# Layer norm of four block rows moved from VectorE to ScalarE, and four more matrix pieces split

**Profile.** How to read it: one execution, slowest core, us unless ns; L and a number is a source line. 1 busy time by engine, 2 the same in 40 slices (tenths; PEclk the granted TensorE clock), 3 DMA queues, 4 the chain that set the end, 5 groups by cost and what they waited for, 6 DMA issues and landing times.

```text
span 968.3 us, 12938 instructions
## 1 busy us (share of the span) xinstructions
PE 953.3 (98%) x4148; PEld 751.2 (78%) x4148; DVE 677.0 (70%) x824; ACT 484.0 (50%) x591; POOL 32.7 (3%) x43
## 2 busy tenths in 40 slices
PE   7999999999999999999999999999999999999997
PEld 3466778888887788888777888887788888877786
DVE  5999989998986655555466555455665555478986
ACT  1266666656555444444344444344444344357874
POOL 0111011010110000000000000000000000000000
PEclk9999999999999999999999999999999999999999
DMA  8998989887675566765766665665656764769992
GB/s 338 408 372 312 340 313 352 284 321 248 231 237 162 171 207 211 264 245 174 240 202 211 242 218 167 234 230 182 210 189 227 265 220 143 268 216 328 399 392 97
DMA packets 105200, 243.81 MB, mean 252 GB/s; under 512 B 42288, under 2 KB 46640, under 8 KB 105136
## 3 DMA queue, kind: packets, MB, share of 16 engines
q1 hardware_dynamic: 97632, 226.86, 66.5%
q0 software_dynamic: 3520, 14.16, 4.1%
q10 hardware_dynamic: 3984, 1.97, 0.7%
HBM read 236.91 MB, written 2.10 MB: 247 GB/s over the span
## 4 chain that ended last, share of the span: by engine, by line
PE 95%; DMA 2%; DVE 1%; ACT 1%; SPq 0%; issue 0%; DVEq 0%; ACTq 0%
PE p_cur L819 17%; PE p_cur L821 17%; PE p_cur L820 17%; PE p_next L819 10%; PE p_next L821 10%; PE p_next L820 10%; PE p_cur L804 5%; PE p_cur L831 3%; DMA raw<-a_pieces 2%; PE p_turn L875 1%; PE p_first L886 1%; PE p_rows L841 1%; PE p_deg L852 1%; ACT a_hi L419 1%; DVE a_lo L561 0%
## 5 line engine op out<-in xcount | busy, mean ns | idle before, releaser
L561 DVE TENSOR_TENSOR a_lo<-raw,a_hi 128x1024 fp32r<-128x1024 f32 x377 | 456.8, 1234 | 203.3 <-ACT a_hi L419 196.9
L419 ACT ACTIVATE a_hi<-raw 128x1024 fp32r<-128x1024 f32 x377 | 386.3, 1053 | 279.0 <-PE p_next L821 258.2
L819 PE MATMUL p_cur<-a_hi,v_hi 128*128 128x512 f32 x740 | 306.5, 414 | 0.3 <-issue 0.2
L821 PE MATMUL p_cur<-a_hi,v_lo 128*128 128x512 f32 x740 | 288.9, 390 | 0.0
L820 PE MATMUL p_cur<-a_lo,v_hi 128*128 128x512 f32 x740 | 288.3, 390 | 0.0
L819 PE MATMUL p_next<-a_hi,v_hi 128*128 128x512 f32 x448 | 177.8, 397 | 0.1
L821 PE MATMUL p_next<-a_hi,v_lo 128*128 128x512 f32 x448 | 174.6, 390 | 0.0
L820 PE MATMUL p_next<-a_lo,v_hi 128*128 128x512 f32 x448 | 174.4, 389 | 0.0
L819 PEld LDWEIGHTS p_cur<-a_hi,v_hi 128*128 128x128 f32 x740 | 139.0, 188 | 37.5 <-issue 10.8
L820 PEld LDWEIGHTS p_cur<-a_lo,v_hi 128*128 128x128 f32 x740 | 139.1, 188 | 36.4 <-issue 9.4
L821 PEld LDWEIGHTS p_cur<-a_hi,v_lo 128*128 128x128 f32 x740 | 138.8, 188 | 29.7
(11 more groups left out here) (109 smaller groups left out, 342.9 us busy)
## 6 DMA issues: line engine op xcount, KB each, us to landing
raw<-a_pieces SPq DMA_DIRECT2D x416, 512.0 KB, 5.4
nodes<-a_nodes POOLq DMA_DIRECT2D x12, 512.0 KB, 5.4
nodes<-a_nodes POOLq DMA_DIRECT2D x8, 640.0 KB, 7.8
nat<-nat SPq DMA_DIRECT2D x240, 16.0 KB, 1.9
yt<-x_nat SPq DMA_DIRECT2D x8, 256.0 KB, 9.1
vt<-x_t SPq DMA_DIRECT2D x8, 256.0 KB, 6.6
out<-nat ACTq DMA_DIRECT2D x7, 256.0 KB, 8.8
nodes<-a_nodes POOLq DMA_DIRECT2D x4, 384.0 KB, 6.0
```

The lines of the kernel that those rows point to most:

```text
L419: nc.scalar.activation(a_hi[:, slot(i), :], raw[:, i % RAW_SLOTS, :], ACT.Copy).then_inc(hi_ready, 1)
L561: nc.vector.tensor_tensor(a_lo[:, slot(i), :], raw[:, i % RAW_SLOTS, :], a_hi[:, slot(i), :].bitcast(F32), ALU.subtract).then_inc(lo_ready, 1)
L819: nc.tensor.matmul(bank[:], vh, hi, start=starts and t == 0, stop=False)
L821: ins = nc.tensor.matmul(bank[:], vl, hi, start=False, stop=ends and t == PT - 1)
```

**Starting point.**

| | before |
|---|---|
| median of three runs | 969.88 us |
| the profiled execution, its own time | 970.48 us |
| its span in the trace | 968.3 us |
| TensorE busy | 953.3 us (98%) |
| VectorE busy | 677.0 us (70%) |
| ScalarE busy | 484.0 us (50%) |
| granted TensorE clock | 0.999 |
| read from HBM | 236.91 MB |

**Computes.**

```python
# x: 4096 x 128, adj: 4096 x 4096, both fp32
A = a * adj + (1 - a) * I                     # _L0_gnn_ref
deg = A.sum(axis=1)
h = where(deg == 0, 0, 1 / deg)[:, None] * A @ x
h = relu(h @ W.T + b)
x = layernorm(x + h)                          # (x - mean) / sqrt(var + 1e-5), over the 128 columns
T0, T1 = x, adj @ x                           # _L1_gnn_ref, K = 5
Tk = 2 * (adj @ Tk-1) - Tk-2                  # k = 2, 3, 4
x = layernorm(x + sum_k coeff[k] * Tk @ theta[k])
```

**Change tried.** For block rows g = 1 to 4 of the first sweep (rows 2 to 5), ScalarE multiplies the projected rows by the inverse degrees, reading the PSUM. VectorE adds the bias in one operation over all four tiles and does relu and residual as before. ScalarE then sums each tile's columns with its accumulator, scales the sums to the negative mean, sums the squared deviations with the accumulator again and takes the root with a scale of 1/128; VectorE's statistics are left out. These rows get a list of stages of their own, in which the projection stands one place earlier, the reciprocal later, and the turn and the first operand earlier. MORE_SPLIT makes four direct pieces split ones: one in g = 2, one in g = 3, two in g = 4.

```diff
@@ -36,7 +36,9 @@
 
 
 BY_NODE = [0, 3, 4, 5, 5, 4, 4, 2]
-MORE_SPLIT = [0, 0, 2, 1, 1, 2, 0, 0]
+MORE_SPLIT = [0, 0, 3, 2, 3, 2, 0, 0]
+
+NORM_BY_ACT = [1, 2, 3, 4]
 COEFF = [float(2.0 / K * np.exp(-TAU * np.cos(np.pi * (k + 0.5) / K))) for k in range(K)]
 
 
@@ -141,6 +143,8 @@
             g = pc["g"]
             if pc["s"] == 0:
                 stages = CLOSING_FIRST if g == 0 else CLOSING_LAST if g == NB - 1 else CLOSING[0]
+                if g in NORM_BY_ACT:
+                    stages = CLOSING_ACT
             elif g == len(steps) - 1:
                 stages = [(0, "tail")]
             elif by_queue(g):
@@ -168,6 +172,7 @@
 ]
 
 
+CLOSING_ACT = [(0, "deg"), (3, "w"), (6, "dev"), (10, "rstd"), (10, "norm"), (14, "turn"), (17, "first")]
 CLOSING_FIRST = [(0, "deg"), (4, "w"), (6, "dev"), (7, "rstd"), (9, "norm"), (12, "turn"), (14, "first")]
 CLOSING_LAST = [(0, "deg"), (1, "w"), (1, "dev"), (1, "rstd"), (1, "norm"), (4, "turn"), (5, "first")]
 
@@ -247,6 +252,7 @@
         std = sb("std", [P, MT])
         rstd = sb("rstd", [P, MT])
         shift = sb("shift", [P, MT])
+        row_sum = sb("row_sum", [P, 3, MT])
 
         p_cur = [ps(f"p_cur{q}", [P, BLK]) for q in range(2)]
         p_next = [ps(f"p_next{q}", [P, BLK]) for q in range(2)]
@@ -276,6 +282,8 @@
         w_done, deg_done, pre_ready, var_ready, std_ready, rstd_ready, nat_ready = (
             sem("w_done"), sem("deg_done"), sem("pre_ready"), sem("var_ready"), sem("std_ready"), sem("rstd_ready"), sem("nat_ready"))
         inv_ready = sem("inv_ready")
+        rows_scaled, rows_summed, mean_ready, squares_summed = (
+            sem("rows_scaled"), sem("rows_summed"), sem("mean_ready"), sem("squares_summed"))
         turned, vt_copied = sem("turned"), sem("vt_copied")
         v_hi_ready, v_lo_ready = sem("v_hi_ready"), sem("v_lo_ready")
         first_done = sem("first_done")
@@ -418,8 +426,39 @@
                     act.wait_ge(piece_used, released[split[pc["at"] - SPLIT_SLOTS]])
                 nc.scalar.activation(a_hi[:, slot(i), :], raw[:, i % RAW_SLOTS, :], ACT.Copy).then_inc(hi_ready, 1)
 
+            def scale_rows(g):
+
+                k = NORM_BY_ACT.index(g)
+                act.wait_ge(w_done, g + 1)
+                act.wait_ge(inv_ready, g + 1)
+                act.wait_ge(nat_ready, MT * g)
+                if g >= 2:
+                    act.wait_ge(turned, turned_due[g - 2])
+                for t in range(MT):
+                    nc.scalar.activation(nat[:, g % 2, t4(t)], p_rows[:, t4(t)], ACT.Copy,
+                                         scale=deg[:, 3, t:t + 1]).then_inc(rows_scaled, 1)
+
+            def deviation_by_sums(g):
+
+                k, rows = NORM_BY_ACT.index(g), nat[:, g % 2, :]
+
+                act.wait_ge(pre_ready, g + 1)
+                for t in range(MT):
+                    nc.scalar.activation(zt[:, t4(t)], rows[:, t4(t)], ACT.Copy,
+                                         accum_out=row_sum[:, 0, t:t + 1]).then_inc(rows_summed, 1)
+                act.wait_ge(rows_summed, MT * (k + 1))
+                if g >= 1:
+                    act.wait_ge(rstd_ready, g)
+                nc.scalar.activation(row_sum[:, 1, :], row_sum[:, 0, :], ACT.Copy, scale=-1.0 / P).then_inc(mean_ready, 1)
+                act.wait_ge(mean_ready, k + 1)
+                for t in range(MT):
+                    nc.scalar.activation(zt[:, t4(t)], rows[:, t4(t)], ACT.Square, bias=row_sum[:, 1, t:t + 1],
+                                         accum_out=row_sum[:, 2, t:t + 1]).then_inc(squares_summed, 1)
+                act.wait_ge(squares_summed, MT * (k + 1))
+                nc.scalar.activation(std[:], row_sum[:, 2, :], ACT.Sqrt, bias=eps[:], scale=1.0 / P).then_inc(std_ready, 1)
+
             def deviation(q):
-                act.wait_ge(var_ready, q + 1)
+                act.wait_ge(var_ready, q + 1 - sum(1 for g in NORM_BY_ACT if g < q))
                 if q == 0:
                     act.wait_ge(eps_ready, 1)
                 else:
@@ -496,6 +535,10 @@
                 q = ln_index(g)
                 if kind == "tail":
                     finish(g)
+                elif kind == "w" and g in NORM_BY_ACT:
+                    scale_rows(g)
+                elif kind == "dev" and g in NORM_BY_ACT:
+                    deviation_by_sums(g)
                 elif kind == "dev":
                     deviation(q)
                 elif kind == "norm" and s == 0:
@@ -626,6 +669,13 @@
 
                 n = steps[g]["n"]
                 rows = nat[:, g % 2, :]
+                if g in NORM_BY_ACT:
+                    dve.wait_ge(rows_scaled, MT * (NORM_BY_ACT.index(g) + 1))
+                    by_tile = rows.rearrange("p (t f) -> p t f", t=MT)
+                    link(nc.vector.tensor_tensor(by_tile, by_tile, bb[:].unsqueeze(1).to_broadcast([P, MT, P]), ALU.add))
+                    nc.vector.scalar_tensor_tensor(out=rows, in0=rows, scalar=0.0, in1=yt[:, col(n)], op0=ALU.max,
+                                                   op1=ALU.add).then_inc(pre_ready, 1)
+                    return
                 dve.wait_ge(w_done, g + 1)
                 dve.wait_ge(inv_ready, g + 1)
                 if g == 0:
@@ -648,8 +698,11 @@
                 if q >= 1:
                     dve.wait_ge(nat_ready, MT * q)
                 link(nc.vector.reciprocal(rstd[:], std[:]))
-                nc.vector.scalar_tensor_tensor(out=shift[:], in0=mv[:, :, 0], scalar=-1.0, in1=rstd[:], op0=ALU.mult,
-                                               op1=ALU.mult).then_inc(rstd_ready, 1)
+                if q in NORM_BY_ACT:
+                    nc.vector.tensor_tensor(shift[:], row_sum[:, 1, :], rstd[:], ALU.mult).then_inc(rstd_ready, 1)
+                else:
+                    nc.vector.scalar_tensor_tensor(out=shift[:], in0=mv[:, :, 0], scalar=-1.0, in1=rstd[:], op0=ALU.mult,
+                                                   op1=ALU.mult).then_inc(rstd_ready, 1)
 
             def split_v_lo(g):
                 s, n = steps[g]["s"], steps[g]["n"]
```

**Predicted.** TensorE was taken to bound the kernel where the change acts, its chain of waits running through matmuls alone. The sum was 969.9 - 1.4 (shorter products) + 0.9 (new waits) = 969.4 us, range 966.8 to 974.5.

**Outcome.** The kernel needs nearly the same time, 0.30% more.

The changed kernel takes 973.27 us (972.13 to 977.28) against 970.10 before, a ratio of 1.0030 with a 95% interval of 1.0022 to 1.0038. It was forecast at 969.4 us, a little faster; it is slower.

What follows compares the result with a forecast made beforehand.

Steps and rivals of the forecast that it cites:

- The work bound: Rows 2 to 5: TensorE busy 140.7 of 141 us, VectorE 134.3, ScalarE 90.7; other engines' savings count only through TensorE.
- totals: Rows 2 to 5, off the path: VectorE ends 4.6 us lighter; ScalarE gains 34.6 us, making 125 of 141.
- The term of the sum that failed: TensorE in rows 2 to 5: at most about 1 us of new waits expected, entered in the sum as +0.9.
- The step under it: Projection to turn: some 11.5 us of work fits where matmuls before left 16.2 us in the fifth row.
- The other term: TensorE's matmuls: four pieces moved from fp32 (1.72 us) to split (1.38 us) save 4 x 0.34 = 1.4 us.
- The strongest way to the other side: ScalarE late in each of four rows, TensorE waiting 1 to 2 us each time: 974.5 us; slower overall had chance 0.25.
- The forecast had 0.67 for either: ScalarE's eight accumulating passes per row: 0.48 + 0.19 us each with the accumulator read, 5.3 us per row.

**Why the prediction was wrong.**

**What the change cost, and the main cause.** The kernel went from 970.10 to 973.27 us, 1.0030 (1.0022 to 1.0038). The cause is the four more split pieces. With the norm moved and the four pieces left direct the kernel took 970.17 us, 0.9991 of before, and TensorE had no idle time between 67 and 208 us. With the four pieces split and nothing else it took 0.19% more than before. With the norm moved and four direct pieces split where they stood, no other piece's kind touched, it took 0.15% more than before, so 0.24% more than with the norm alone. In the two profiled executions the stretch from the second to the sixth block row's degrees, where the change acts, grew by 2.2 us (142.19 to 144.41). TensorE's products got 1.4 us shorter there, so its waits grew by 3.6 us. These executions are 1.9 us apart and the medians 3.2; no trace shows what makes up the rest.

**The move of the norm is not without a part.** The ratios of the two halves alone make 1.0010 together, and the whole change has 1.0030, 0.0020 more; an estimate from the three intervals puts that at give or take 0.0016. The traces show why that can be: the moved norm and its list of stages take slack, that is the time for which the normalised rows lie ready before TensorE turns them. It costs nothing as long as some is left. From the end of ScalarE's normalisation to the start of the turn, one profiled execution each:

| closing of block row | 2 | 3 | 4 | 5 |
|---|---|---|---|---|
| before, us of slack | 6.0 | 3.5 | 3.2 | 2.3 |
| norm moved, the pieces direct | 1.0 | 1.8 | 2.1 | 0.7 |
| changed kernel | 0.1, waited for | 0.1, waited for | 0.5 | 0.1, waited for |

**The work bound was read rightly, the slack was not.** That TensorE is busy for 140.7 of 141 us is true and says that nothing else can make it faster. It does not say how much later the other engines may come. That was answered by totals (VectorE 4.6 us lighter, ScalarE at 125 of 141), and totals were no guide: VectorE did get lighter (134.3 to 127.8 us of 141), ScalarE was busy for 107.3, less than forecast, and TensorE waited all the same.

**The term of the sum that failed** is "at most about 1 us of new waits on TensorE". It was 3.6 us. The step under it was that some 11.5 us of work from the projection to the turn fit where the matmuls leave 16.2. In the changed kernel 15.5 us passed in the fourth row's closing (140.51 to 156.01), since the short operations stand in program order behind pieces: the root was ready at 149.5 and VectorE came to its reciprocal at 153.95. The other term held: a direct piece steps at 1.72 us and six split products at 0.23 each, so 1.4 us for four pieces. By the Trainium skill, "FP8 and Floating Point Precision", section "TensorE Precision Notes", a true fp32 product is four passes through the array. With three products in place of four passes an estimate from that page would be a quarter saved, and the trace gives a fifth (1.38 for 1.72).

**Where the waits are.** They are at hand-offs between engines: before the transposition (three times, 0.52 to 0.81 us, for ScalarE's normalised rows), before the projection (0.75, for VectorE's join), before the first operand (0.57, for ScalarE's copy). One short operation that TensorE needs stands in its engine's program order behind sums and a_lo of pieces. It is seen best with the order of all other pieces kept: VectorE did six operations of 1.14 us between 132.8 and 139.6 us, one of them the a_lo of a piece that had been direct, and only then the 0.7 us join for which TensorE stood 1.9 us. One late hand-off feeds the next, since VectorE waits for the operand that comes out of it (v_lo in the changed kernel at 133.44, with the norm alone moved at 128.83) and is late for its next join (139.72 against 136.05).

The third block row's closing, changed kernel, VectorE. Its wait ends when ScalarE, through with the norm, has made an a_hi; the reciprocal comes at 118.84, after four operations.

```profile
114.29 2.36 DVE L604 TENSOR_TENSOR a_lo<-raw,a_hi 128x1024 fp32r<-128x1024 f32 x2 [1.00 <-issue]
116.57 1.22 DVE L597 TENSOR_TENSOR col_sum<-col_sum,raw 128x1024 f32<-128x1024 f32 x1
117.71 1.22 DVE L604 TENSOR_TENSOR a_lo<-raw,a_hi 128x1024 fp32r<-128x1024 f32 x1
118.84 0.17 DVE L700 RECIPROCAL rstd<-std 128x4 f32<-128x4 f32 x1
```

ScalarE then, idle for 1.89 us before its four passes, and TensorE behind it:

```profile
119.25 1.65 ACT L471 ACTIVATE nat<-nat,shift,rstd 128x128 f32<-128x128 f32 x4 [1.89 <-DVE shift L702]
```

```profile
119.91 0.39 PE L874 MATMUL p_cur<-a_hi,v_lo 128*128 128x512 f32 x1
120.95 0.66 PE L928 MATMUL p_turn<-ident,nat 128*128 128x128 f32 x4 [0.65 <-ACT nat L471]
```

With the norm moved and the four pieces direct, VectorE does three operations there:

```profile
113.29 1.22 DVE L604 TENSOR_TENSOR a_lo<-raw,a_hi 128x1024 fp32r<-128x1024 f32 x1 [1.36 <-issue]
114.43 1.22 DVE L597 TENSOR_TENSOR col_sum<-col_sum,raw 128x1024 f32<-128x1024 f32 x1
115.57 1.22 DVE L604 TENSOR_TENSOR a_lo<-raw,a_hi 128x1024 fp32r<-128x1024 f32 x1
116.70 0.17 DVE L700 RECIPROCAL rstd<-std 128x4 f32<-128x4 f32 x1
```

The reciprocal came at 116.70, and the turn at 120.55 found its rows ready since 118.8. It had 1.8 us of slack, and VectorE's reciprocal 2.1 us later, with TensorE 0.4 us sooner, used it up. 1.14 of the 2.1 us is the one operation more, the a_lo of a piece that had been direct. In the fourth row's closing it is three operations in place of two.

**The strongest way to the other side was named half rightly.** It was that ScalarE falls behind in each row and TensorE waits 1 to 2 us for a_hi or for the turned rows, 974.5 us. Normalised rows were waited for three times; for a_hi there was hardly a wait. But its ground, ScalarE's load, is refuted as a cause by itself: the whole load with the pieces direct costs nothing. The slack that the moved norm takes shows in other waits too: ScalarE's waits for VectorE's shift grew from 2.0 to 9.7 us between 60 and 210, VectorE's for a_hi from 3.5 to 9.9. With the four pieces direct they are 7.9 and 9.3, without harm.

**What else was tried.** In the changed kernel, taking VectorE's a_lo of four split pieces away gave 1.0020 of before, ScalarE's a_hi 1.0029, both 1.0019, four pieces' sums 1.0020. Later places for TensorE's stages gave 1.0022 and moved the waits to other sites. MORE_SPLIT feeds a formula that moves the other split and by-node pieces too; leaving those in their old places gave 1.0015. A norm shorter by the pass over the squares gave 1.0013. None of them gives the whole loss back, so neither the list nor the formula's order nor an engine's added amount at those four pieces is the whole cause by itself.

**What stays open** is how the 3.6 us divide. An a_lo that now stands just ahead of a reciprocal or a join is seen to make it late by 1.14 us. The run with both engines' work on four split pieces taken away bears that out: of the four only one stood ahead of a reciprocal and behind VectorE's wait for ScalarE, and there the reciprocal followed the a_lo that had waited by 2.36 us in place of 3.41. No run takes all such a_lo away, so the total is argued and not shown. Besides them there are TensorE that reaches the hand-off sooner, the slots of a_hi and a_lo that the four pieces occupy (a direct piece takes none), and the by-node transfers that ScalarE waits for in program order (in the third row's closing it stood 2.2 us for one ahead of the copy that TensorE waited for, and 0.7 with the pieces direct). Thinning the a_lo in the kernel that keeps the old order, or a second buffer for the by-node sums, would tell; neither was made. The gain of the norm alone, 0.09% with an interval that ends at 0.9999, is small, and the trace puts it on waits of TensorE that the kernel before had (gaps of 0.40 and 0.20 us).

**What to carry to other kernels.**

When the bounding engine is busy all the time, its own row says what a saving is worth but nothing about how late its suppliers may be; read that from each hand-off, as the time between the supplier's end and the consumer's start, in the rows that the change touches. Here one hand-off had 3.5 us before, 1.8 once the norm was moved, less than two of the 1.14 us operations that could slip in ahead of it. And where a constant feeds a formula that spreads work, changing it by one moves the others too: test the two halves of a change apart, since here the half that looked like the risk cost nothing by itself and the half that looked like the gain was the loss.

**What the runs showed of the hardware.**

The accumulator's read after an activation takes 0.19 us but overlaps the next pass: four copies with it stepped at 0.30 us each, four squares at 0.39, in the changed kernel. The forecast had 0.67 for either.

GpSimd's addition of the two halves (half_sum, 128x512) and VectorE's operations beside it hold each other up, and mostly the one or the other pays. Before the change the addition took 2.20 us each of five times between 60 and 210 us, and two a_lo of VectorE beside one, 2.36 us elsewhere, took 3.44 (timeline of the kernel before):

```profile
126.81 3.44 DVE L561 TENSOR_TENSOR a_lo<-raw,a_hi 128x1024 fp32r<-128x1024 f32 x2
...
126.98 2.20 POOL L402 TENSOR_TENSOR half_sum<-col_sum 128x512 f32<-128x512 f32 x1 [2.60 <-DVE col_sum L554]
```

In the changed kernel three of the five took 2.20 us and two 4.47 (3.11 on average), one of them on the chain of waits at 166.85; VectorE's three a_lo beside that one took 3.49, 1.14 each from start to start as elsewhere. The other values seen are about 3.34: the steps are of one a_lo. It is not what the change lost: with the norm moved and the pieces direct, three of the five were long (3.34, 3.33 and 4.48), and TensorE waited for nothing.

VectorE's a_lo takes 1.22 us for 1024 columns and 1.14 from start to start. The Trainium skill, "VectorE: DVE Perf Modes", section "The perf-mode tier table", has an fp32 addition or subtraction of two tensors at the lowest mode only, 2293 ns for 2048 elements; half of that, an estimate from the page, is 1.15 us, and the trace agrees.
